# A layernorm, gathered-attention and FP4 feed-forward layer on eight cores: prologue reordered, feed-forward blocks 8-8-6, statistics of x on ScalarE

## The chip, the cores and the metric

One Trainium2 chip, eight NeuronCores. Each core runs the same program on two of the sixteen sequences (2 x 2048 rows of 1024 values) and holds its own copy of all weights; the cores don't talk to each other. The metric is the device time of one launch in microseconds, taken on the slowest core. Time before: 1516.9 us, median of three runs (1501.25, 1516.9, 1519.84).

## The reference

```python
def fp4_quant_dequant(x):                    # blocks of 16 along the last dimension
    scale = max(max|block| / 6, 1e-12)
    return nearest of {0, .5, 1, 1.5, 2, 3, 4, 6} to block / scale, times scale
xn = layernorm(x)
qkv = xn @ Wqkv + bqkv                       # 16 heads of 64
# rows are taken in the order of `mapping`; each block of 64 queries attends to the
# 64 keys of its own segment (every 4th of 256 positions, masked beyond the sequence)
attn = softmax(q k' / 8) v, heads joined, @ Wproj + bproj
gate, y = fp4(xn) @ fp4(w_gate).T, fp4(xn) @ fp4(w_up).T     # 1024 -> 2816
ffn = fp4(silu(gate) * y) @ fp4(w_down).T                    # 2816 -> 1024
out = x + attn + ffn
```

The FP4 values are rebuilt in bf16, so TensorE multiplies bf16 throughout.

## The kernel before, in words

Everything is written engine by engine, each engine's instructions in a fixed order with semaphores between them. There is no scheduler: the order in the file is the order on the chip. PE is TensorE, DVE VectorE, ACT ScalarE, POOL GpSimd, SP SyncE. A tile is 128 rows; a core has NTT = 32 of them.

**Prologue.** POOL issues the weight loads (f32 in HBM, bf16 in SBUF: Wk, Wq, Wv, Wp) and gathers the rows of x that serve as keys ("k", 0 to 7) and as queries ("q", 0 to 31). DVE takes mean and variance (`norm_stats`, `norm_aggr`), POOL the power -1/2 (`norm_scale`), ACT applies it (`apply`), PE transposes (`turn_x`), ACT copies the transpose out (`untwist_x`). PE makes the keys of sequence 0 (`keys`, 8 fills), the queries of the first two tiles (`queries`, 4 fills) and the values (`values`, 8 fills). ACT writes keys and values to DRAM, from where POOL gathers them for each tile (`gather_k`, `gather_v`). Between these, DVE and ACT quantise the first NPRO = 11 pieces ("chunks") of the feed-forward weights, for which SP loads the rows.

**Slots.** One slot `j` for each tile. PE: `scores(j)`, `weigh(j-1)`, two `queries` fills, one `turn_x`, two `project(j-2)` fills, `more_fills(j)` (keys and values of sequence 1, from the list MORE), `turn_a(j-1)`. DVE: `score_max`, `score_sub`, the sums and the division of the attention (`attend_out`), the statistics of a later tile, and one or two weight chunks. A chunk costs DVE `w_absmax`, `w_scale`, `w_recip`, `w_divide`, and one chunk later `w_round`, `w_rescale`; it costs ACT two passes (`quant`), SP a load and a store or a DMA transpose. CHUNKS lists them: w_down first, in pieces of 768 columns, then rows of w_gate and w_up of 1024. The slots 0 to 27 hold 49 chunks: 21 slots with two, 7 with one.

**Feed-forward.** The 2816 inner columns are cut into three blocks of PB = 9, 9 and 4 times 128. A unit is (tile, block): PE runs gate and up (`L938`, `L946`, in chunks UCH of 384 or 512 columns, eight matmuls each), and four units later (LAG) `down` (`L966`). ACT does silu and the copy out of PSUM, DVE the product, the block maxima and the quantisation with ACT's two passes (`hki`, `hc`) between, SP the DMA transpose `hqT`. The blocks 0 and 1 are quantised in the slots. The weights of block 2 are quantised late, during the first units: 12 chunks (LATE), one every three units, in DVE's `l_pre`, `l_divide`, `l_post` and one ACT step. Until they are there, the first NSHORT = 20 tiles run two units only; their block 2 is held and runs between the units of the last twelve tiles, with x read back from DRAM (`stash`, `xqH`). Each group of units adds its sum to `out` by a DMA with addition. For each tile x is loaded again (`xb`), normalised and quantised one to two tiles ahead: `x_stats` and `x_aggr` on DVE, `x_scale` (three small operations) on POOL, `x_norm` on ACT, `x_pre` on DVE, `x_cells` and `x_centres` on ACT, `x_round` and `x_rescale` on DVE, a DMA transpose `xqT`.

The order of the slots and units hangs on a few tables; the lines that matter:

```python
PB = [9, 9, 4]
NPRO = 11
CHUNK_END = [min(NCH, NPRO + ((j + 1) * (NCH - NPRO) + 27) // (NTT - 4)) for j in range(NTT)]
LATE_AT = [2 + 3 * c for c in range(NLATE)]
NSHORT = 20
```

## Time and profile before

| | |
|---|---|
| median of three runs | 1516.9 us |
| lowest, highest run | 1501.25, 1519.84 us |
| span of the profiled execution, slowest core | 1489.1 us (all cores 1478.9 to 1489.1) |
| PE busy | 1332.8 us, 90% |
| DVE busy | 1169.1 us, 79% |
| ACT busy | 924.2 us, 62% |
| POOL busy | 390.4 us, 26% |
| mean granted TensorE clock, this core | 0.972 |

The span runs from the first to the last instruction of the profiled execution. A time of its own is not given for that execution; the runs lie 12 us (lowest) to 31 us (highest) above its span, the median 27.8 us. The page gives busy times of each engine; matmul ends are modelled, so a busy PE is not PE at its peak. The stages on the profiled core: prologue up to the first slot at 120 us, slots to 549 us, feed-forward from 549 us to the end.

### The profile page before, as it was taken

The numbers are of one execution on the slowest core, as the hardware profiler recorded it, in microseconds if no ns is written. First come the engines' busy times: TensorE is split into PE (matmuls) and PEld (weight loads), VectorE is DVE, ScalarE is ACT, GpSimd is POOL, SyncE is SP. The second block draws the span as 40 slices with busy tenths as digits, with TensorE's granted clock in tenths as the row PEclk, the third lists the DMA queues.
The fourth block names the chain that finished last, engine by engine and source line by source line (L and its number), as shares of the span: only waits on it lengthen the run. The fifth ranks groups of instructions, "written<-read, shape, count | busy, mean of one in ns | idle before, by whom it ended". The sixth has DMA issues, their size and how long they took to land.

```text
span 1489.1 us, 29531 instructions; the slowest of 8 cores (1478.9 to 1489.1 us)
## 1 busy us (share of the span) xinstructions
PE 1332.8 (90%) x9681; PEld 746.0 (50%) x9681; DVE 1169.1 (79%) x1689; ACT 924.2 (62%) x1354; POOL 390.4 (26%) x473
## 2 busy tenths in 40 slices
PE   1753999988888789999999999999999999999996
PEld 0322555555555545555555555555555555555552
DVE  4547687999999867999999999988577777776753
ACT  2635786777777754666666666665465566556553
POOL 6324343555554320212112122121111111111000
PEclk9975999999999999999999999999999999999999
DMA  9967567999999669787777786767466665565735
GB/s 210 212 185 213 154 216 214 234 215 222 234 226 219 163 161 155 147 135 142 128 171 124 146 150 123 154 110 148 94 108 120 107 112 111 107 117 110 118 66 80
DMA packets 257998, 229.29 MB, mean 154 GB/s; under 512 B 204724, under 2 KB 210484, under 8 KB 257592
## 3 DMA queue, kind: packets, MB, share of 16 engines
q1 hardware_dynamic: 221792, 115.91, 37.2%
q0 software_dynamic: 28128, 90.33, 32.1%
q10 hardware_dynamic: 7928, 21.17, 3.7%
...
HBM read 128.22 MB, written 75.53 MB: 137 GB/s over the span
## 4 chain that ended last, share of the span: by engine, by line
PE 67%; issue 10%; ACT 8%; DVE 6%; DMA 6%; SPq 1%; POOL 1%; ACTq 0%; DVEq 0%; POOLq 0%
PE acc L966 19%; PE psPV L946 19%; PE psS L938 13%; PE psT L938 6%; PE acc L802 3%; DMA Wv_sb<-Wqkv 3%; PE acc L856 3%; ACT wki L977 2%; ACT wc L981 1%; ACT xnT L1002 1%; DMA xgk<-xin,xidx 1%; PE acc L788 1%; DVE smax L1313 1%; SPq L477 1%; ACT po L1061 1%
## 5 line engine op out<-in xcount | busy, mean ns | idle before, releaser
L946 PE MATMUL psPV<-wuT,xqT 128*128 128x384 bf16 (+1 forms) x1632 | 304.9, 330 | 0.0
L966 PE MATMUL acc<-wdT,hqT 128*128 128x512 bf16 x1152 | 258.9, 379 | 3.7 <-ACT pp L1191 2.2
L946 PEld LDWEIGHTS psPV<-wuT,xqT 128*128 128x128 bf16 x1632 | 160.1, 98 | 111.5 <-issue 1.4
L938 PE MATMUL psS<-wgT,xqT 128*128 128x384 bf16 (+1 forms) x1112 | 208.6, 331 | 2.7 <-ACT sg L1233 2.7
L966 PEld LDWEIGHTS acc<-wdT,hqT 128*128 128x128 bf16 x1152 | 112.4, 98 | 135.0 <-issue 5.5
L1237 ACT COPY su<-psPV 128x384 f32<-128x384 f32 (+1 forms) x224 | 111.3, 497 | 99.5 <-PE psPV L946 98.8
L1203 ACT ACTIVATE hki<-sg 128x1152 int16<-128x1152 f32 (+1 forms) x96 | 94.2, 982 | 105.2 <-DVE sg L1537 105.2
L938 PEld LDWEIGHTS psS<-wgT,xqT 128*128 128x128 bf16 x1112 | 108.8, 98 | 85.8 <-issue 3.4
L633 POOL TENSOR_SCALAR xr<-xst 128x1 f32<-128x1 f32 x32 | 7.3, 229 | 483.2 <-DVE xst L1352 482.4
L722 POOL DMA_DIRECT2D out<-pp x52 | 52.6, 1012 | 302.5 <-ACT pp L1191 245.0
L802 PE MATMUL acc<-xnT,Wq_sb 128*128 128x256 bf16 x1024 | 122.8, 280 | 7.6 <-issue 5.1
L856 PE MATMUL acc<-Wp_sb,atT 128*128 128x512 bf16 x512 | 128.5, 396 | 0.0
L1507 DVE TENSOR_TENSOR sg<-sg,su 128x1152 f32<-128x1152 f32 (+1 forms) x96 | 108.2, 1127 | 20.6 <-ACT su L1237 20.6
L1512 DVE TENSOR_SCALAR hc<-hc 128x1152 uint16<-128x1152 uint16 (+1 forms) x96 | 38.7, 403 | 96.9 <-ACT hc L1214 96.7
L1537 DVE TENSOR_TENSOR sg<-sg,hrc 128x1152 f32<-128x1152 f32 (+1 forms) x96 | 108.7, 1133 | 6.9
L802 PEld LDWEIGHTS acc<-xnT,Wq_sb 128*128 128x128 bf16 x1024 | 100.5, 100 | 23.2 <-issue 8.4
L1233 ACT ACTIVATE sg<-psS 128x384 f32<-128x384 f32 (+1 forms) x150 | 76.0, 507 | 57.0 <-PE psS L938 56.8
L1518 DVE TENSOR_TENSOR hc<-hc,hsc 128x1152 bf16<-128x1152 f16 (+1 forms) x96 | 108.2, 1127 | 0.1
L1515 DVE TENSOR_REDUCE ham<-sg 128x72 f32<-128x1152 f32 (+1 forms) x96 | 107.9, 1124 | 0.1
L1214 ACT ACTIVATE hc<-hki 128x1152 f16<-128x1152 int16 (+1 forms) x96 | 94.1, 980 | 9.9 <-ACT hki L1203 0.4
L603 POOL DMA_INDIRECT Kb<-kd,kgi x64 | 65.8, 1028 | 117.9 <-DVE smax L1313 89.9
L938 PE MATMUL psT<-wgT,xqT 128*128 128x384 bf16 (+1 forms) x520 | 95.6, 327 | 0.0
...
## 6 DMA issues: line engine op xcount, KB each, us to landing
...
```

The lines of the kernel that those rows point to most:

```text
L802: m = pe.matmul(a[:, 256 * i:256 * (i + 1)], Wq_sb[:, k, 128 * c:128 * (c + 1)], xnT[pair % 2][:, k, :], start=(k == 0), stop=(k == NKC - 1))
L856: m = pe.matmul(a[:], atT[j % 2][:, c, :], Wp_sb[:, c, 512 * oc:512 * (oc + 1)], start=False, stop=(c == NKC - 1))
L938: m = pe.matmul(psG[g % 3][:, 0:iw], xq[:, k, :], wgT[p][:, k, i0:i0 + iw], start=(k == 0), stop=(k == NKC - 1))
L946: m = pe.matmul(psV[g % 3][:, 0:iw], xq[:, k, :], wuT[p][:, k, i0:i0 + iw], start=(k == 0), stop=(k == NKC - 1))
L966: m = pe.matmul(psD[oc], hqT[u % 4][:, k, :], wrows, start=(u == G_START[n] and k == 0), stop=(u == G_LAST[n] and k == PB[p] - 1))
L1203: h_k.inc(act.activation(hki[:, 0:hw], sg[u % 2][:, 0:hw], AF.Copy, scale=QS14, bias=-0.5))
L1214: h_vh.inc(act.activation(hc[u % 2][:, 0:hw].bitcast(FP16), hki[:, 0:hw], AF.Copy, scale=C_MUL, bias=C_ADD))
L1237: copy_ev.inc(act.copy(su[s % 2][:, i0:i0 + iw], psV[g % 3][:, 0:iw]))
L1507: h_mul.inc(dve.tensor_mul(h, h, su[u % 2][:, 0:16 * nb]))
L1515: h_am.inc(dve.tensor_reduce(ham[:, 0:nb], blocks(h), AX.X, ALU.max, apply_absolute_value=True))
L1518: h_out.inc(dve.tensor_tensor(blocks(w.bitcast(BF16)), blocks(w.bitcast(FP16)), spread(hsc[b % 2][:, 0:nw], nw), ALU.mult))
L1537: h_v.inc(dve.tensor_tensor(blocks(h), blocks(h), spread(hrc[:, 0:nb], nb), ALU.mult))
```

## The change

1. **Blocks.** PB becomes 8, 8, 6, gate and up run in chunks of 512 (blocks 0, 1) and 384 (block 2). Fewer weights are quantised ahead: 16 chunks of w_down (1024 wide) and 32 of gate and up, 48 in place of 60. Block 2's share grows from 12 late chunks to 20 (12 of 1024 columns, 8 of 768), one every 2.5 units, with two load buffers; NSHORT becomes 28, so four tiles run all three units and each is followed by seven held ones. The read-back of x has three buffers.
2. **Slots.** A table CHUNK_IN says how many chunks each slot holds: 40 over 28 slots, 12 with two and 16 with one. The fills of sequence 1 (values first, now) stand in slots 3 to 14, one or two in each. The k tiles 4 to 7 are turned in slots 2 to 5, not 0 and 1.
3. **Prologue.** NPRO is 8. Order of the loads: Wk with the k rows behind its first two pieces, then q 0 and 1, Wv, Wq, Wp. PE makes values before queries. SP starts weight rows only after Wk has landed. Statistics of k come before any chunk on DVE. Values have eight staging buffers. Both first key gathers and value gathers are issued ahead of slot 0.
4. **Statistics of x** in the feed-forward, from tile 2 on: ACT sums x (`x_sums`), POOL makes the mean, ACT sums the squares of x minus mean (`x_squares`), POOL makes scale and shift (`x_spread`). DVE's two `bn_stats` and `bn_aggr` go. `x_norm` moves one unit later on ACT, `x_pre` to the end of the unit on DVE, `down_out` ahead of `x_centres`.

```diff
-PB = [9, 9, 4]
-OFFB = [0, 9, 18]
+PB = [8, 8, 6]
+OFFB = [0, 8, 16]
...
-NPRO = 11
-CHUNK_END = [min(NCH, NPRO + ((j + 1) * (NCH - NPRO) + 27) // (NTT - 4)) for j in range(NTT)]
+NPRO = 8
+CHUNK_IN = [2, 1, 1, 1, 1, 1, 2, 1, 2, 1, 2, 1, 2, 1, 2, 2, 1, 2, 1, 2, 1, 2, 1, 2, 1, 2, 1, 1]
...
-LATE = [(k, r) for r in range(OFFB[2], NIC) for k in ("g", "u")] + [("d", r) for r in range(0, NKC, 2)]
+LATE = [(k, r) for r in range(OFFB[2], NIC) for k in ("g", "u")] + [("d", r) for r in range(NKC)]
...
-LATE_AT = [2 + 3 * c for c in range(NLATE)]
+LATE_AT = [2 + (5 * c) // 2 for c in range(NLATE)]
-NSHORT = 20
+NSHORT = 28
...
-MORE = [("kt", 1, hp) for hp in range(HP)] + [("v", 1, kt, oc) for kt in range(4) for oc in range(2)]
+MORE = [("v", 1, kt, oc) for kt in range(4) for oc in range(2)] + [("kt", 1, hp) for hp in range(HP)]
+MORE_IN = [0, 0, 0, 1, 1, 1, 1, 2, 1, 2, 1, 2, 1, 2, 1]
...
+                sync.wait_ge(ld_wk.h, 16 * NKC)
...
+                def x_sums(t):
+                    act.wait_ge(xld[t % 2].h, 16 * (t // 2 + 1))
+                    act.wait_ge(x_vh.h, t)
+                    if t >= 4:
+                        act.wait_ge(x_mn.h, t - 3)
+                    x_sum.inc(act.activation(xki[:].bitcast(BF16), xb[t % 2][:], AF.Identity,
+                                             accum_out=xst[t % 2][:, 0:1]))
+
+                def x_squares(t):
+                    act.wait_ge(x_mn.h, t - 1)
+                    x_sq.inc(act.activation(xki[:].bitcast(BF16), xb[t % 2][:], AF.Square,
+                                            bias=xr[t % 2][:, 3:4], accum_out=xst[t % 2][:, 1:2]))
...
+                def x_mean(t):
+                    pool.wait_ge(x_sum.h, t - 1)
+                    x_mn.inc(pool.tensor_scalar(xr[t % 2][:, 3:4], xst[t % 2][:, 0:1], -1.0 / D, None, ALU.mult))
+
+                def x_spread(t):
+                    ss, o = xst[t % 2], xr[t % 2]
+                    pool.wait_ge(x_sq.h, t - 1)
+                    pool.wait_ge(x_n.h, t - 1)
+                    x_e.inc(pool.tensor_scalar(o[:, 2:3], ss[:, 1:2], 1.0 / D, 1e-5, ALU.mult, ALU.add))
+                    pool.wait_ge(x_e.h, t + 1)
+                    x_p.inc(pool.tensor_tensor(o[:, 0:1], o[:, 2:3], mhalf[:], ALU.pow))
+                    pool.wait_ge(x_p.h, t + 1)
+                    x_rs.inc(pool.tensor_scalar(o[:, 1:2], o[:, 3:4], o[:, 0:1], None, ALU.mult))
```

**Order on POOL at the start of the program, before** (xgk and xg are gathered rows of x, lnr the scale of a row; the three small operations on lnr are one `norm_scale`):

```order
L640 DMA Wk_sb<-Wqkv 128x1024 x4
L587 DMA xgk_51<-xin,xidx 128x1024
...
L645 DMA Wk_sb<-Wqkv 128x1024 x4
L595 DMA xgk_55<-xin,xidx 128x1024
L595 DMA xgk_56<-xin,xidx 128x1024
L649 DMA Wq_sb<-Wqkv 128x1024 x4
...
L653 DMA Wq_sb<-Wqkv 128x1024 x4
...
L595 DMA xgk_57<-xin,xidx 128x1024
L595 DMA xgk_58<-xin,xidx 128x1024
L659 DMA rows<-bvp 2x1024
L661 DMA Wv_sb<-Wqkv 128x1024 x8
```

The same place in the changed kernel:

```order
L669 DMA Wk_sb<-Wqkv 128x1024 x2
L602 DMA xgk_51<-xin,xidx 128x1024
...
L669 DMA Wk_sb<-Wqkv 128x1024 x6
...
L610 DMA xgk_55<-xin,xidx 128x1024
...
L610 DMA xgk_56<-xin,xidx 128x1024
...
L685 DMA rows<-bvp 2x1024
L669 DMA Wv_sb<-Wqkv 128x1024 x8
...
L669 DMA Wq_sb<-Wqkv 128x1024 x4
L610 DMA xgk_57<-xin,xidx 128x1024
L610 DMA xgk_58<-xin,xidx 128x1024
L669 DMA Wq_sb<-Wqkv 128x1024 x4
```

Wv has moved ahead of the eight pieces of Wq and of the rows for q 2 and 3.

**Order on ACT in one short tile of the feed-forward, before** (hki and hc are the two passes over h, xki and xc those over x, pp the sum that goes to `out`, the silu and copy pairs left out):

```order
L1203 ACTIVATE hki<-sg_137 128x1152
L1073 ACTIVATE xki<-xb_134 128x1024
L1214 ACTIVATE hc_157<-hki 128x1152
L1079 ACTIVATE xc_136<-xki 128x1024
L1191 COPY pp_156<-acc 128x512 x2
...
L1068 ACTIVATE xb_133<-xb_133,xr_129 128x1024
L1203 ACTIVATE hki<-sg_138 128x1152
L1214 ACTIVATE hc_158<-hki 128x1152
```

And in the changed kernel:

```order
L1249 ACTIVATE hki<-sg_142 128x1024
L1119 ACTIVATE xki<-xb_138 128x1024
L1263 ACTIVATE hc_164<-hki 128x1024
L1237 COPY pp_162<-acc 128x512 x2
L1125 ACTIVATE xc_140<-xki 128x1024
...
L1109 ACTIVATE xki,xst_133<-xb_139 128x1024
L1249 ACTIVATE hki<-sg_143 128x1024
L1114 ACTIVATE xki,xst_133<-xb_139,xr_135 128x1024
L1263 ACTIVATE hc_165<-hki 128x1024
L1101 ACTIVATE xb_139<-xb_139,xr_135 128x1024
```

L1109 is `x_sums`, L1114 `x_squares`: the second stands between the two passes over h of the tile's second unit, and `x_norm` (L1068, now L1101) has gone from in front of them to behind.

**Order on DVE around the statistics, before** (from the second unit's division by the scale, through the first unit of the next tile, up to `x_pre`):

```order
L1507 TENSOR_TENSOR sg_138<-sg_138,su_140 128x1152
L1512 TENSOR_SCALAR hc_157<-hc_157 128x1152
L1515 TENSOR_REDUCE ham<-sg_138 128x72
L1518 TENSOR_TENSOR hc_157<-hc_157,hsc_149 128x1152
L1347 BN_STATS xst_128<-xb_134 128x6
L1348 BN_STATS xst_128<-xb_134 128x6
L1524 TENSOR_SCALAR hsc_150<-ham 128x72
L1352 BN_AGGR xst_128<-xst_128 128x2
...
L1388 TENSOR_TENSOR lrow<-lrow,lrc 128x1024
L1357 TENSOR_REDUCE wam<-xb_134 128x64
```

And in the changed kernel:

```order
L1567 TENSOR_TENSOR sg_142<-sg_142,su_144 128x1024
L1572 TENSOR_SCALAR hc_165<-hc_165 128x1024
L1575 TENSOR_REDUCE ham<-sg_142 128x64
L1578 TENSOR_TENSOR hc_165<-hc_165,hsc_157 128x1024
L1582 TENSOR_SCALAR hsc_156<-ham 128x64
L1588 RECIPROCAL hrc<-hsc_156 128x64
L1593 TENSOR_TENSOR sg_142<-sg_142,hrc 128x1024
L1409 TENSOR_REDUCE wam<-xb_138 128x64
L1413 TENSOR_SCALAR xsc_128<-wam 128x64
L1415 RECIPROCAL wrc<-xsc_128 128x64
L1417 TENSOR_TENSOR xb_138<-xb_138,wrc 128x1024
L1445 TENSOR_TENSOR lrow_151<-lrow_151,lrc 128x1024
```

The three statistics instructions are gone, and `x_pre` (the maxima of x at L1357, now L1409) stands ahead of the late chunk's step, no longer behind it.

## Rows read from the trace of the kernel before

**Rows 1.** Windows of the stages: length, busy time by engine, clock, DMA share, GB/s.

```profile
0.00:155.00 155.00, 70.99 (x523) 41.15 (x523) 85.28 (x160) 73.87 (x94) 68.36 (x111) 0.82 0.84 199
...
350.00:508.00 158.00, 128.51 (x1632) 83.22 (x1631) 149.56 (x217) 121.22 (x163) 76.00 (x76) 0.97 0.97 218
...
675.00:1037.00 362.00, 362.00 (x2047) 200.08 (x2045) 328.88 (x415) 234.04 (x345) 70.67 (x78) 1.00 0.74 142
1037.00:1450.00 413.00, 413.00 (x2176) 212.72 (x2175) 287.48 (x445) 235.64 (x381) 54.29 (x68) 1.00 0.59 106
```

**Rows 2.** Chain of waits in the prologue: start, length, what.

```profile
40.05 39.59 DMA Wv_sb<-Wqkv
```

**Rows 3.** Timeline of PE, first fill of values: start, length, idle before.

```profile
80.09 0.59 PE L785 MATMUL acc<-rows,sel 128*128 128x512 bf16 x1 [9.67 <-DMA Wv_sb<-Wqkv]
```

**Rows 4.** Timeline of DVE: the score maxima of slots 0, 2, 16, 19, 20 and 28.

```profile
120.54 1.23 DVE L1313 TENSOR_REDUCE smax<-psS 128x16 f32<-128x1024 f32 x1
...
155.20 1.23 DVE L1313 TENSOR_REDUCE smax<-psS 128x16 f32<-128x1024 f32 x1 [5.25 <-PE psS L823]
...
349.35 1.23 DVE L1313 TENSOR_REDUCE smax<-psS 128x16 f32<-128x1024 f32 x1 [0.67 <-PE psS L823]
...
391.95 1.22 DVE L1313 TENSOR_REDUCE smax<-psS 128x16 f32<-128x1024 f32 x1
...
401.82 1.22 DVE L1313 TENSOR_REDUCE smax<-psS 128x16 f32<-128x1024 f32 x1 [0.30 <-PE psS L823]
...
507.52 1.23 DVE L1313 TENSOR_REDUCE smax<-psS 128x16 f32<-128x1024 f32 x1 [1.81 <-PE psS L823]
```

**Rows 5.** Timeline of PE: two starts of slots without idle time between, and a fill.

```profile
400.71 0.59 PE L818 MATMUL psS<-rows,sel 128*128 128x512 bf16 x2
...
411.13 0.59 PE L818 MATMUL psS<-rows,sel 128*128 128x512 bf16 x2
...
193.18 1.89 PE L775 MATMUL acc<-xnTk,Wk_sb 128*128 128x512 bf16 x8
```

**Rows 6.** Timeline of PE in the feed-forward: down of a unit, then gate and up.

```profile
1093.96 4.05 PE L966 MATMUL acc<-wdT,hqT 128*128 128x512 bf16 x18
1097.84 1.46 PE L938 MATMUL psS<-wgT,xqT 128*128 128x384 bf16 x8
1099.14 1.46 PE L946 MATMUL psPV<-wuT,xqT 128*128 128x384 bf16 x8
```

**Rows 7.** First gate of the feed-forward and last down of the program, on PE.

```profile
549.07 1.46 PE L938 MATMUL psS<-wgT,xqT 128*128 128x384 bf16 x8
...
1475.79 1.89 PE L966 MATMUL acc<-wdL,hqT 128*128 128x512 bf16 x8 [0.84 <-ACT pp L1191]
```

**Rows 8.** Groups by shape on DVE: busy, mean ns of one, idle before.

```profile
L1537 DVE TENSOR_TENSOR sg<-sg,hrc 128x1152 f32<-128x1152 f32 x64 | 86.7, 1355 | 4.6
L1347 DVE BATCH_NORM_STATS2 xst<-xb 128x6 f32<-128x512 f32 x32 | 22.0, 688 | 0.6 <-DMA xb<-xin 0.6
L1388 DVE TENSOR_TENSOR lrow<-lrow,lrc 128x1024 f32<-128x1024 f32 x12 | 14.6, 1218 | 0.0
```

**Rows 9.** Timeline of DVE in a short tile: the wait for hc, x_pre, the next product.

```profile
805.11 0.46 DVE L1512 TENSOR_SCALAR hc<-hc 128x1152 uint16<-128x1152 uint16 x1 [0.96 <-ACT hc L1214]
...
814.36 1.21 DVE L1357 TENSOR_REDUCE wam<-xb 128x64 f32<-128x1024 f32 x1
...
817.85 1.35 DVE L1507 TENSOR_TENSOR sg<-sg,su 128x1152 f32<-128x1152 f32 x1
```

**Rows 10.** Timeline of ACT in the same tile.

```profile
801.84 1.16 ACT L1203 ACTIVATE hki<-sg 128x1152 int16<-128x1152 f32 x1 [1.77 <-DVE sg L1537]
802.91 1.04 ACT L1073 ACTIVATE xki<-xb 128x1024 int16<-128x1024 f32 x1
...
812.92 1.24 ACT L1068 ACTIVATE xb<-xb,xr 128x1024 f32<-128x1024 f32 x1 [1.17 <-POOL xr L637]
```

**Rows 11.** Groups by shape: a table load on ACT, the last small operation of x_scale on POOL.

```profile
L1233 ACT ACT_TABLE_LOAD x1 | 1.3, 1283 | 0.0
...
L637 POOL TENSOR_SCALAR xr<-xst,xr 128x1 f32<-128x1 f32 x32 | 40.4, 1262 | 5.8 <-POOL xr L635 5.8
```

More of the change, by code:

```diff
@@ L51, with query_and_key, turned_in, applied_in @@
 NKT = 8
+def query_and_key(j, q):
+    tiles = [("q", q)] if q < NTT else []
+    return tiles + ([("k", j + 2)] if 2 <= j < 6 else [])
+def turned_in(j):
+    return query_and_key(j, j + 4)
+def applied_in(j):
+    return [("q", 4), ("q", 5)] if j == 0 else turned_in(j + 1)
+def normed_in(j):
+    first = {0: [("q", 4), ("q", 5)], 5: [("q", 10), ("q", 11)]}
+    if j in first:
+        return first[j]
+    return turned_in(j + 1) if j < 5 else turned_in(j + 2)
 def norm_order():
     order = [("k", i) for i in range(4)] + [("q", j) for j in range(4)]
-    order += [("q", 4), ("k", 4), ("k", 5), ("q", 5), ("k", 6), ("k", 7)]
-    order += [("q", j) for j in range(6, NTT)]
+    for j in range(NTT):
+        order += turned_in(j)
     return {e: n for n, e in enumerate(order)}
@@ L374, in build_nc @@
         kt_st = mksem("kt_st")
-        v_st = [mksem(f"v_st{i}") for i in range(4)]
+        v_st = [mksem(f"v_st{i}") for i in range(8)]
         z_st = mksem("z_st")
@@ L872, in _ @@
                     keys(0, hp)
-                for f in range(4):
-                    queries(0, f)
-                turn_x(("q", 2))
-                for kt in range(2):
+                for kt in range(4):
                     values(0, kt, 0)
                     values(0, kt, 1)
+                turn_x(("q", 2))
+                for f in range(2):
+                    queries(0, f)
                 turn_x(("q", 3))
-                for kt in range(2, 4):
-                    values(0, kt, 0)
-                    values(0, kt, 1)
+                for f in range(2, 4):
+                    queries(0, f)
                 for j in range(NTT + 1):
+                    turns = turned_in(j) if j < NTT else []
                     if j < NTT:
@@ L1145, in _ @@
                     pair = j // 2 + 1
-                    if pair < NT and j >= 2:
+                    if pair < NT and j >= 1:
                         query_out(pair, 2 * (j % 2))
@@ L1203, in _ @@
                         h_k.inc(act.activation(hki[:, 0:hw], sg[u % 2][:, 0:hw], AF.Copy, scale=QS14, bias=-0.5))
+                    for t in range(2, NTT):
+                        if s == FIRST_OF[t - 2] + 1:
+                            x_squares(t)
                     for t in xt:
@@ L1215, in _ @@
                                                 scale=C_MUL, bias=C_ADD))
+                    for n in range(NSHORT):
+                        if s == G_LAST[n] + LAG + 1:
+                            down_out(n)
+                    for t in range(2, NTT):
+                        if s == FIRST_OF[t - 2] + 1:
+                            x_norm(t)
                     for t in xt:
@@ L1242, in _ @@
                         if s == FIRST_OF[t - 2]:
-                            x_norm(t)
+                            x_sums(t)
             @blk.vector
@@ L1411, in _ @@
                 vst_ok.inc(dve.memset(vst[3][:, :, 64:65], 1.0))
+                for i in range(4):
+                    norm_stats(("k", i))
+                    norm_aggr(("k", i))
                 dve.wait_ge(ld_mr.h, 16)
                 mk_f.inc(dve.tensor_scalar(mrf[:], mri[:], -2047.0, 0.0, ALU.add, ALU.max))
-                chunk(0)
                 dve.wait_ge(mk_f.h, 1)
@@ L1491, in _ @@
                 for s in range(0, NU + 2):
-                    for t in range(2, NTT):
-                        if s == FIRST_OF[t - 2] + 1:
-                            x_pre(t)
                     u = s - 1
@@ L1499, in _ @@
                     post = 0 <= b < NU
-                    xt = [t for t in range(2, NTT) if s == FIRST_OF[t - 2]]
                     xr_ = [t for t in range(2, NTT) if s == FIRST_OF[t - 1]]
@@ L1537, in _ @@
                         h_v.inc(dve.tensor_tensor(blocks(h), blocks(h), spread(hrc[:, 0:nb], nb), ALU.mult))
+                    for t in range(2, NTT):
+                        if s == FIRST_OF[t - 2] + 1:
+                            x_pre(t)
                     for c in range(NLATE):
```

381 lines of the change are left out of this document (192 added, 189 removed).

## The prediction

> **What bounds the kernel now.** I read the page for the stages, then windows for each stage [rows 1], then the timelines of PE and DVE where one waits for the other.
>
> The feed-forward, from the first gate at 549 us to the last down at 1476 us [rows 7], is PE's: in the windows 675 to 1037 and 1037 to 1450 PE is busy in all of the 362 and 413 us, at full clock [rows 1]. Nothing that DVE or ACT gives up there saves time. What matters is only whether they stay below PE's pace, and DVE is near it: 328.88 of 362 us, 91% [rows 1].
>
> The slots are DVE's. From 350 to 508 us DVE is busy 149.56 of 158 us, PE 128.51 [rows 1]. The maxima of slot 19 start at 391.95 and of slot 20 at 401.82, 9.87 us for a slot with one chunk. Slots 16 to 19 hold three pairs and this single: 401.82 - 349.35 = 52.47 us, so a slot with two chunks takes (52.47 - 9.87) / 3 = 14.2 us [rows 4]. PE alone needs 411.13 - 400.71 = 10.42 us for a slot, and 1.9 us more for each extra fill [rows 5]. The DMA share of 0.97 in that window is full too, but DVE's starts are hardly ever held by a transfer there, so I take it as a companion, not as the bound.
>
> The prologue is DMA's. PE is busy 71 of the first 155 us at a mean clock of 0.82 [rows 1]. Wv lands at 79.6 us [rows 2], and PE, with keys and queries long made, sits idle for 9.67 us before the first value [rows 3]. Slot 0 begins on DVE at 120.5 us and slot 2 only at 155.2 [rows 4], since keys, values and the turned rows for them come late.
>
> **Prologue and slots 0 and 1.** Until Wv lands, the queues have carried (read from the kernel's list of loads, f32 as read) Wk, Wq, Wv at 4.2 MB, eight gathers at 0.52 MB, and 5.3 MB of weight rows, stores of chunks, zeros and keys: 22.1 MB in 78 us, 3.5 us for a MB. In the changed order only Wk, six gathers and Wv stand before it, with 4.6 MB of the rest: 16.2 MB, so I place Wv at about 59 us in place of 79.6. From there the path is no longer one transfer but a chain through three engines. The eight fills of values take PE from 59 to about 77 (from 80 to 95 before for six of them). ACT puts chunks 2, 3 and 4 between their copies, and DVE gives the statistics of q 2 only after chunk 5, which needs ACT's part of chunk 4: about 84. Then POOL, `apply`, ACT's part of chunk 5, DVE's chunk 6, the statistics of q 3: `apply` of q 3 ends near 97, the last two query fills near 104, and DVE has chunk 7 to end before its first maxima: 110 in place of 120.5. Wq lands at 88 by the same rate and is just hidden. Slot 0 (two chunks, 14.5 us) and slot 1 (one, 12) replace 34.7 us, since both gathers of keys and values are issued ahead. Slot 2 then starts at 136.5 in place of 155.2: **-18.5 us**. Bounds: if the later stores and gathers hold the values up as before, -5; if the query chain hides behind the values, -28. I stay at the value worked out.
>
> **Slots 2 to 15.** Before, 349.35 - 155.20 = 194.2 us [rows 4]. Now slot 2 has one chunk and a k tile to turn, 11.2. Slots 3 to 5 have one chunk, one fill and a k tile: PE 10.4 + 1.9 + 0.5 = 12.8, DVE about 9.9 + 1.5, so 13 each. Slots 6 to 13 alternate: two chunks with one fill (DVE 14.2, PE 12.3), one chunk with two fills (DVE 9.9, PE 14.2). If PE can run on while DVE is at its second chunk, a pair costs PE's 26.5; if every slot waits for its slower engine, 28.4. I take 27: four pairs, 108. Slots 14 and 15 have two chunks, 28. Sum 186: **-8 us** (bounds 0 and -12).
>
> **Slots 16 to 27.** Before 507.52 - 349.35 = 158.2 us for nine slots with two and three with one [rows 4]. Now six and six: 6 x (14.2 + 9.9) = 144.6; with PE's 10.4 in the single ones 147.6. I take 146: **-12 us** (bounds -8 and -14). The four last slots and the way to the first gate, 549.07 - 507.52 = 41.6 us, hold no more chunks before or after: 0.
>
> **Feed-forward, PE.** 18 matmuls of 512 take 1097.84 - 1093.96 = 3.88 us, 0.216 each, and a chunk of eight of 384 takes 1.30 [rows 6]. A unit of nine was 3.88 + 6 x 1.30 = 11.68, one of four 24 x 0.216 = 5.18: 64 x 11.68 + 32 x 5.18 = 913. Now a unit of eight is 48 x 0.216 = 10.36, one of six 12 x 0.216 + 4 x 1.30 = 7.79: 64 x 10.36 + 32 x 7.79 = 912. **-1 us**. The last unit is half as large again in the chain gate, DVE, ACT, DVE, transpose, down, with less of other work to cover it: **+2 us**.
>
> **Feed-forward, DVE and ACT.** The cover of everything that is added is PE's time, and for a short tile that falls from 23.37 to 20.72 us. DVE was busy 328.88 / (362 / 23.37) = 21.2 us a tile [rows 1]. Off go the two statistics and their sum, 2 x 0.60 (start to start) + 0.13, and the eight passes over h (L1537 and its like) shrink from 1355 ns by 0.13 each, the length of L1388 being 1218 [rows 8], with some 0.15 more in small operations. On comes a late chunk every 1.25 tiles in place of every 1.5, 4.7 us each: +0.6. Sum 21.2 - 1.3 - 1.0 - 0.15 + 0.6 = 19.3 of 20.72, 93% in place of 91%.
>
> The idle 1.4 us must hold what DVE waits. It waits for `hc` where nothing lies between its division and its rounding: 0.96 us before L1512, when x_cells (1.04) stood between ACT's two passes [rows 9, 10]. Now x_squares stands there in the tile's second unit. No row shows an activation with an accumulator. The nearest are 1.04 us (xki) and 1.24 us (xb, with scale and shift) [rows 10]; I take 1.2 each, and up to twice that as the far end. DVE then waits about 2.1 us less whatever late work stands there (1.1 to 3.8 us in seven or eight of ten units), 0.5 us a tile on average. In the other unit x_pre, 817.85 - 814.36 = 3.49 us [rows 9], now covers x_cells. With 0.7 us of the small waits inside its own chains, DVE comes to 20.7 to 21.0 us a tile for the 15 tiles with wide late chunks, against PE's 20.72, and to 20.1 for the ten tiles of narrow ones. ACT comes to some 16 us a tile (+2.4 for the sums and squares, +0.5 for `down_out` and late work, less the narrower passes), 77%. PE's buffers (three banks, two copies of h, four units to down) let DVE lag by some 6 us before a gate or a down is late. The deficit, 15 x 0.2 = 3 us, is partly swallowed: **+3 us** (bounds 0 and +30, one us a tile). The longer way of the scale, ACT, POOL (three operations, the last 1262 ns [rows 11]) and ACT, ends near 6.3 us into a unit where DVE asks for x after 8: covered. Nothing on SP or in the groups with held units comes near PE: DVE is busy 287 of 413 us there and is 4.6 of 7.79 us in a held unit of six.
>
> **Sum**, against the profiled execution: -18.5 - 8 - 12 - 1 + 2 + 3 = -34.5, span 1489.1 to 1454.6. The median lies 27.8 us over that span; I carry this over: 1516.9 - 34.5 = **1482 us**, 2.3% less. From 2% on (30 us, under 1486.6 or over 1547.2) a measurement of this kernel tells a change.
>
> **Rivals.**
> 1. *The feed-forward turns to DVE and ACT.* DVE has 0 to 0.3 us a tile too little by my own count; if an accumulating activation costs twice, or the small waits add up, a tile takes 21.7 and 28 of them add 28 us. 1482 - 3 + 28 = 1507, no change. For it: 93% busy with two more ACT passes in its loop. Against: DVE is at 97% or more of whole stretches in the slots with no harm but its own length.
> 2. *The transfers bind the prologue as before.* Wv comes sooner, but Wq, Wp, the gathers and 1024 wide chunk rows are the same bytes, and slot 2 moves by 5 us only: 1482 + 13 = 1495. Against: PE's idle 9.67 us was for Wv alone.
> 3. *It gains more.* Slot 2 at 126.5, pairs of slots at PE's or DVE's bare pace, no lag in the feed-forward: 1482 - 10 - 7 - 3 = 1462.
> 4. *Table loads in the loop, slower.* If Square has no place in the table with Silu, every tile from 2 on switches twice: 1283 ns each [rows 11], 2.57 us a tile, all on the way from DVE's division to its rounding and to the next silu. DVE's loop goes from 21.0 to 23.6 us, and 28 short tiles cost 28 x 2.85 = 80 in place of 3: 1482 + 77 = **1559 us**. It decides as soon as one switch a tile sits in that loop, for DVE has under 0.3 us to give. For it: the profile has no Square. Against: Identity, Copy and Silu ran through the feed-forward with one load, so simple functions share a table. The Trainium skill ("ScalarE: Activation LUTs", section on table sets) says that cheap functions are in every set and that a switch is about 2.7 us with its drain; the trace agrees as far as Copy and Identity go. By that price the estimate for this case would be about 1640, were Square not one of the cheap ones.
> 5. *The held units.* Seven in a row of 7.79 us with an addition to `out` each; before, some stood 5.18 us apart and PE did not wait, so I give it nothing of its own.
>
> **Chances.** Forecast 0.52 (1466 to 1500, about two thirds of it under 1486.6), rival 1 0.17, rival 2 0.08, rival 3 0.16, rival 4 0.07. Faster 0.35 + 0.16 = 0.5, within 2% 0.17 + 0.17 + 0.08 = 0.43 with rounding, slower 0.07. The range 1450 to 1522 leaves out rival 4 and the outer parts of rivals 1 and 3; the forecast's own part is 1466 to 1500.
>
> **What would show it.** First value fill near 59 us, maxima of slot 0 near 110 and of slot 2 near 136. Slots 16 to 27 in 146 us with DVE still the busiest. First gate near 511 us. In the short tiles down to down 20.7 us twice over two units, DVE 93% busy, x_sums and x_squares 1.0 to 1.3 us each. Two table loads in all. The forecast is wrong if PE shows idle time in the short tiles (rival 1, rival 4 if with loads), if slot 2 starts after 145 us (rival 2), or if the pairs of slots 6 to 13 take over 28.4 us.

## The result: slower, and the profile after

The changed kernel takes 1544.05 us (median of 4 runs, 1537.11 to 1550.9) against 1513.4 for the kernel before on the same chip: ratio 1.024, 95% interval 1.016 to 1.032. It is slower, by 2.4%; the interval leaves open whether by more or less than 2%. 1482 was forecast. Some executions hold the cores of one die back, whatever the kernel; such runs are left out of every ratio, and where a profile shows such a die, the text names the cores that are read.

The profiles show more of a difference than the times do. The time of a run lies 1.5 to 1.7 us above the span of its slowest core in every run that has both. The profiled execution of the changed kernel is one of the four timed ones, 1540.6 us of span for 1542.18. The profiled one of the kernel before, 1489.1, was quicker than each of its four timed runs. So the slowest cores of the two profiles are 51.5 us apart and the timed medians 30.7. The stages below are compared between profiles.

The page of the changed kernel, on core 7 (first line: the span; second: busy time by engine):

```profile
span 1540.6 us, 28507 instructions; the slowest of 8 cores (1515.0 to 1540.6 us)
...
PE 1342.4 (87%) x9169; PEld 701.3 (46%) x9169; DVE 1127.4 (73%) x1579; ACT 983.5 (64%) x1419; POOL 381.4 (25%) x511
```

The same windows as in [rows 1] (the last one shorter), with the same columns:

```profile
0.00:155.00 155.00, 66.37 (x463) 38.15 (x467) 76.22 (x128) 64.28 (x79) 58.78 (x98) 0.83 0.87 192
350.00:508.00 158.00, 126.33 (x1593) 82.21 (x1592) 136.82 (x199) 114.56 (x154) 75.46 (x81) 0.95 0.95 208
675.00:1037.00 362.00, 353.78 (x1627) 158.90 (x1626) 321.77 (x419) 264.02 (x383) 65.14 (x102) 1.00 0.79 148
1037.00:1170.00 133.00, 130.57 (x606) 59.12 (x605) 112.89 (x149) 96.34 (x141) 22.46 (x36) 1.00 0.80 149
```

In the third, PE was busy for all of the 362 us before. Now 8.2 of them are idle, though DVE, which I had watched, is less busy than it was. The stages are told apart by the score maxima, which open each slot. Timeline of DVE, slots 0, 2, 6, 16 and 31 (start, length, idle before):

```profile
117.25 1.23 DVE L1367 TENSOR_REDUCE smax<-psS 128x16 f32<-128x1024 f32 x1
...
157.00 1.22 DVE L1367 TENSOR_REDUCE smax<-psS 128x16 f32<-128x1024 f32 x1 [7.71 <-PE psS L857]
...
235.24 1.22 DVE L1367 TENSOR_REDUCE smax<-psS 128x16 f32<-128x1024 f32 x1 [9.47 <-PE psS L857]
...
376.07 1.22 DVE L1367 TENSOR_REDUCE smax<-psS 128x16 f32<-128x1024 f32 x1 [2.63 <-PE psS L857]
...
557.96 1.22 DVE L1367 TENSOR_REDUCE smax<-psS 128x16 f32<-128x1024 f32 x1 [1.56 <-PE psS L857]
```

Before, slot 2 began at 155.20 and slot 16 at 349.35 [rows 4]. Read so on all eight cores, the medians in us are as follows (the expectations quote some of these stages from fewer cores, so 78.7 for 79.2, 979.8 for 979.5 and 965.7 for 965.8). The last column but one is the span less the start of slot 31: the way into the feed-forward and the feed-forward. The forecast's own start of slot 2 (136.5) and stages stand beside them, the start of slot 0 was to be 110:

| stage | before | forecast | after | stats_ahead | apply_last | combined |
|---|---|---|---|---|---|---|
| slot 0 starts | 121.7 | 110 | 117.8 | 120.2 | 115.0 | 118.0 |
| slot 2 starts | 157.8 | 136.5 | 156.8 | 155.3 | 147.2 | 142.8 |
| slots 2 to 5 | 54.4 | 50.2 | 79.2 | 52.4 | 61.8 | 52.7 |
| slots 6 to 15 | 133.1 | 136 | 140.4 | 138.0 | 139.3 | 137.8 |
| slots 16 to 27 | 157.0 | 146 | 149.0 | 144.9 | 148.1 | 149.2 |
| slot 31 to the end | 952.5 | 956.5 | 979.5 | 975.7 | 978.0 | 956.1 |
| span | 1483.2 | - | 1532.7 | 1491.4 | 1503.0 | 1467.0 |

(952.5 + 4, the forecast's terms for the feed-forward, is its 956.5; stats_ahead is read on cores 0 to 3.) Two stages carry the loss: slots 2 to 5 with 25 us, the feed-forward with 27. The 18.5 us that were to be gained ahead of slot 2 came to 1.

**Slots 1 to 5.** What a slot looks like now, slot 4 on core 7. DVE takes the statistics of two tiles at the end of slot 3, then waits 8.6 us for the scores:

```profile
183.70 0.69 DVE L1357 BATCH_NORM_STATS2 lnst<-xg 128x6 f32<-128x512 f32 x1
...
186.08 0.40 DVE L1363 BATCH_NORM_AGGREGATE lnst<-lnst 128x2 f32<-128x12 f32 x2
195.08 1.23 DVE L1367 TENSOR_REDUCE smax<-psS 128x16 f32<-128x1024 f32 x1 [8.60 <-PE psS L857]
```

POOL's first and last small operation of that tile's scale:

```profile
186.50 0.24 POOL L637 TENSOR_SCALAR lnr<-lnst 128x1 f32<-128x1 f32 x1 [4.41 <-DVE lnst L1363]
...
187.63 0.27 POOL L641 TENSOR_SCALAR lnr<-lnst,lnr 128x1 f32<-128x1 f32 x1 [0.18 <-POOL lnr L639]
```

ACT, which stands still for that scale, and then copies what PE had long made:

```profile
188.04 1.24 ACT L1022 ACTIVATE xn<-xg,lnr 128x1024 bf16<-128x1024 f32 x1 [4.71 <-POOL lnr L641]
189.19 1.05 ACT L1094 COPY po<-acc 128x512 f32<-128x512 f32 x2
```

And PE, which waits for that copy, for a free bank:

```profile
189.90 0.45 PE L819 MATMUL acc<-rows,sel 128*128 128x512 bf16 x1 [4.95 <-ACT po L1094]
```

The tile is not needed in this slot. It is turned in the next one. But its `apply` stands on ACT ahead of the copies of this slot, and its statistics at the end of DVE's slot, so every copy waits for DVE, POOL and ACT in turn. Before, and from slot 6 on, the statistics are a slot older.

The wait costs more than its idle time. The fill of values behind it runs slowly:

```profile
190.14 3.54 PE L822 MATMUL acc<-Wv_sb,xnTk 128*128 128x512 bf16 x8
```

A fill took 1.89 us before [rows 5]. Windows of slots 2 to 5, before (core 3) and after (core 7), columns as above, the granted clock third from the end:

```profile
155.00:213.00 58.00, 55.32 (x640) 33.78 (x633) 44.63 (x75) 41.95 (x62) 20.34 (x28) 1.00 0.59 184
157.00:235.00 78.00, 58.02 (x585) 36.08 (x580) 42.96 (x68) 42.41 (x57) 27.85 (x40) 0.83 0.47 139
```

PE was busy 55 of 58 us at full clock, and is busy 58 of 78 at 0.83.

**Feed-forward.** In unit 10 SP issues three transposes in a row (start, length of the issue, what):

```profile
681.56 1.22 SPq L549 DMA_TRANSPOSE hqT<-hc  x1
683.59 1.22 SPq L557 DMA_TRANSPOSE xqT<-xc  x1
684.90 9.25 SPq L575 DMA_TRANSPOSE wgT<-lc  x1
694.24 0.99 SPq L511 DMA_DIRECT2D lrow<-wg  x1
```

The third holds the queue for 9.25 us, and the one of x, issued at 683.59, lands 14.1 us later:

```profile
xqT<-xc SPq DMA_TRANSPOSE x1, 14.1
```

PE is there first. Timeline of PE, three of its waits in the short tiles, one for a held unit, and the last but one down:

```profile
609.51 3.57 PE L971 MATMUL psT<-wgT,xqT 128*128 128x512 bf16 x8 [7.50 <-DMA xqT<-xc]
697.93 2.90 PE L971 MATMUL psS<-wgT,xqT 128*128 128x512 bf16 x8 [3.52 <-DMA xqT<-xc]
...
1122.43 1.89 PE L971 MATMUL psT<-wgT,xqT 128*128 128x512 bf16 x8 [2.43 <-DMA xqT<-xc]
1236.51 1.46 PE L971 MATMUL psT<-wgT,xqH 128*128 128x384 bf16 x8 [1.57 <-DMA xqH<-xq_dram]
...
1520.51 4.79 PE L999 MATMUL acc<-wdL,hqT 128*128 128x512 bf16 x12 [6.99 <-DMA hqT<-hc]
```

On this core there are five waits for xqT after the first, together 10.0 us, and six for xqH, 7.0 us. Here too the matmuls behind a wait are slow: eight of 512 take 3.57 us behind the first one (granted clock 0.50 from 609.5 to 613 us) and 2.90 behind the second, 1.89 otherwise. Before, on core 3, two waits at the start of the feed-forward, 2.71 us for ACT and 1.50 for wdT, were the only ones over 1.2.

### The profile page after: what moved, and what is told of

The parts are those of the page before. It is cut to its first block, busy times and chain, and to the rows that moved or that the text cites. A ratio compares the mean times of both kernels' runs of the same rounds, so it can differ in the third digit from the quotient of the medians.

```text
span 1540.6 us, 28507 instructions; the slowest of 8 cores (1515.0 to 1540.6 us)
## 1 busy us (share of the span) xinstructions
PE 1342.4 (87%) x9169; PEld 701.3 (46%) x9169; DVE 1127.4 (73%) x1579; ACT 983.5 (64%) x1419; POOL 381.4 (25%) x511
## 4 chain that ended last, share of the span: by engine, by line
PE 32%; issue 26%; DVE 16%; ACT 11%; DMA 11%; POOL 1%; SPq 1%; ACTq 1%; DVEq 1%; POOLq 0%
PE acc L999 8%; PE psPV L979 8%; PE psS L971 5%; PE psT L971 3%; DMA wgT<-lc 2%; PE acc L836 2%; DMA Wv_sb<-Wqkv 2%; PE acc L890 2%; DVE wam L1409 2%; ACT hc L1263 1%; PE acc L822 1%; DMA Kb<-kd,kgi 1%; ACT wki L1010 1%; ACT wc L1014 1%; DVE sg L1593 1%
## 5 line engine op out<-in xcount | busy, mean ns | idle before, releaser
L979 PE MATMUL psPV<-wuT,xqT 128*128 128x512 bf16 (+1 forms) x1088 | 254.5, 377 | 0.0
L971 PE MATMUL psS<-wgT,xqT 128*128 128x512 bf16 (+1 forms) x728 | 170.8, 378 | 7.9 <-DMA xqT<-xc 7.9
L1291 ACT COPY su<-psPV 128x512 f32<-128x512 f32 (+1 forms) x192 | 106.4, 554 | 55.5 <-PE psPV L979 55.3
L1567 DVE TENSOR_TENSOR sg<-sg,su 128x1024 f32<-128x1024 f32 (+1 forms) x96 | 107.6, 1121 | 43.3 <-ACT su L1291 43.1
L1249 ACT ACTIVATE hki<-sg 128x1024 int16<-128x1024 f32 (+1 forms) x96 | 95.2, 992 | 44.9 <-DVE sg L1593 44.9
L1593 DVE TENSOR_TENSOR sg<-sg,hrc 128x1024 f32<-128x1024 f32 (+1 forms) x96 | 108.7, 1132 | 7.2 <-DVE hrc L1588 0.5
L1578 DVE TENSOR_TENSOR hc<-hc,hsc 128x1024 bf16<-128x1024 f16 (+1 forms) x96 | 108.1, 1126 | 0.1
L1575 DVE TENSOR_REDUCE ham<-sg 128x64 f32<-128x1024 f32 (+1 forms) x96 | 107.8, 1123 | 0.3
L1237 ACT COPY pp<-acc 128x512 f32<-128x512 f32 x120 | 67.0, 585 | 52.6 <-PE acc L999 51.0
L1367 DVE TENSOR_REDUCE smax<-psS 128x16 f32<-128x1024 f32 x32 | 39.1, 1222 | 81.6 <-PE psS L857 81.5
L1263 ACT ACTIVATE hc<-hki 128x1024 f16<-128x1024 int16 (+1 forms) x96 | 94.0, 980 | 6.3 <-ACT hki L1249 1.3
```

Of the source, the lines that this page charges most:

```text
L971: m = pe.matmul(psG[g % 3][:, 0:iw], xq[:, k, :], wgT[p][:, k, i0:i0 + iw], start=(k == 0), stop=(k == NKC - 1))
L979: m = pe.matmul(psV[g % 3][:, 0:iw], xq[:, k, :], wuT[p][:, k, i0:i0 + iw], start=(k == 0), stop=(k == NKC - 1))
L1249: h_k.inc(act.activation(hki[:, 0:hw], sg[u % 2][:, 0:hw], AF.Copy, scale=QS14, bias=-0.5))
L1263: h_vh.inc(act.activation(hc[u % 2][:, 0:hw].bitcast(FP16), hki[:, 0:hw], AF.Copy, scale=C_MUL, bias=C_ADD))
L1291: copy_ev.inc(act.copy(su[s % 2][:, i0:i0 + iw], psV[g % 3][:, 0:iw]))
L1567: h_mul.inc(dve.tensor_mul(h, h, su[u % 2][:, 0:16 * nb]))
```

## The experiments

Theory A: in slots 0 to 5 the chain above is the loss. Theory B: the feed-forward loses to the order of SP's queue and of the units, not to a short engine. The rivals are those of the prediction, the first (DVE and ACT) above all.

**stats_ahead.** Statistics and scale a slot ahead everywhere, q 4 and q 5 ahead of the loop. On POOL the gathers of q 5, q 6 and k 4 move up with them.

```diff
 def normed_in(j):
-    first = {0: [("q", 4), ("q", 5)], 5: [("q", 10), ("q", 11)]}
-    if j in first:
-        return first[j]
-    return turned_in(j + 1) if j < 5 else turned_in(j + 2)
+    return turned_in(j + 2)
...
```

> The changed kernel with the statistics and the scale of each tile taken a slot before its apply in all slots (q 4 and q 5 ahead of slot 0), as slots 6 and later have it. Theory A (in slots 0 to 5 statistics on DVE, scale on POOL and apply on ACT of the same tile stand in one slot, a chain on which PE's turn waits): slots 2 to 6, 78.2 us after the change and 57.6 before, come back to 58 to 62 us; the maxima of slot 31 start at 533 to 540 us in place of 558; the kernel takes 18 to 24 us less than the changed one, about 1522 us. Rival (the fills and the k tiles themselves, or transfers, bind these slots): slots 2 to 6 stay over 72 us and the kernel gains under 6 us.

On cores 0 to 3 slots 2 to 5 take 52.4 us, 13.1 each, and slot 31 begins at 516.1, 38 us sooner than in the changed kernel and 15 sooner than before. The timed ratio to the kernel before is 1.014, interval 0.984 to 1.044, from two runs: no verdict by itself. The stage is clear: 51.2 to 58.2 us on the eight cores against 78.0 to 79.5 in the changed kernel. The slots that carried the loss show on core 3:

```profile
152.06 1.22 DVE L1362 TENSOR_REDUCE smax<-psS 128x16 f32<-128x1024 f32 x1
...
165.95 1.23 DVE L1362 TENSOR_REDUCE smax<-psS 128x16 f32<-128x1024 f32 x1 [3.16 <-PE psS L851]
...
204.55 1.23 DVE L1362 TENSOR_REDUCE smax<-psS 128x16 f32<-128x1024 f32 x1 [2.52 <-PE psS L851]
```

Slots 0 and 1 got only some 5 us shorter (34.4 in place of 39.1). `apply` of q 4 came at 119 on core 3, the gather of q 6 is issued behind it, and DVE waited 8.14 us for that gather.

**scale_first and apply_last** ask which link of the chain costs. The first puts POOL's scale ahead of its gathers' waits, the second moves only ACT's applies of slots 1 to 5 to the end of the slot, statistics left where they were:

```diff
...
-                    if nexts and 2 <= j < 6:
-                        apply(nexts[0])
...
                     if j >= 1:
                         untwist_a(j - 1)
+                    if 1 <= j < 6:
+                        for e in nexts:
+                            apply(e)
```

> The changed kernel with POOL's scale of the tile in slots 1 to 5 issued ahead of its two waits for the gathers of the next slot. If in theory A the gathers' waits on POOL hold the scale, slots 2 to 6 fall from 78.7 to 65 to 72 us. If the scale comes late because the statistics do (they stand at the end of DVE's slot), slots 2 to 6 stay within 2 us, or get longer as the gathers are later.

> The changed kernel with the applies of slots 1 to 5 moved to the end of ACT's slot, so that copies out of PSUM and the untwist of the attention no longer stand behind them. If what costs is ACT's order (PE waits for copies held behind an apply), slots 2 to 6 fall from 78.7 to 60 to 66 us with the statistics still in the same slot. If the chain itself (statistics, scale, apply, turn) sets the slot, they stay over 74.

scale_first: 85.2 us for slots 2 to 5, worse by 6; with this edit the gathers stand behind the wait for the statistics. apply_last: 61.8 us, and slots 0 and 1 take 32.2 in place of 39.1. So 17 of the 25 us lost in slots 2 to 5, and 7 in slots 0 and 1, come from the place of `apply` on ACT. (Slot 2 begins 10 us sooner, but 3 of them lie ahead of slot 0, where this edit changes nothing: with the same prologue slot 0 began at 112.6 to 117.8 in the runs here.) The rest, 61.8 to 52.4 us, is gone in stats_ahead, and so comes with the late statistics or with the gathers that moved with them. Core 3, ACT in slot 3: the applies stand behind the last copy and wait for nothing.

```profile
177.28 1.01 ACT L1043 COPY atT<-psT 128x1024 bf16<-128x1024 bf16 x1 [0.56 <-ACT vst L1065]
178.19 1.25 ACT L1022 ACTIVATE xn<-xg,lnr 128x1024 bf16<-128x1024 f32 x1
```

**late_odd and late_even** shift the late chunks so that their transposes stand in odd units only (never beside the transpose of x) or in even ones only. SP issues a transpose three units behind its LATE_AT, so even values give odd units. The change has half and half. late_odd is below; late_even has 3 in the place of the first 2.

```diff
-LATE_AT = [2 + (5 * c) // 2 for c in range(NLATE)]
+LATE_AT = [2 + 2 * ((5 * c) // 4) for c in range(NLATE)]
```

> The changed kernel with the late chunks' places moved to even units only, so that their transposes stand in odd units, never in a unit that also issues the transpose of x. Theory B (a late transpose behind that of x on SP's queue, 9.25 us for its issue and 14.1 us until xqT lands, makes the gate wait): PE's idle time for xqT in the short tiles, 10 us, falls to under 3 and the kernel takes 6 to 10 us less. Rival (xqT lands late because of the two additions to out on POOL's queue, 1 MB at the same time): the waits stay, under 3 us gained.

> The changed kernel with every late chunk's transpose in an even unit, behind the transpose of x on SP's queue (the opposite of late_odd; the chunks come as often). Theory B: where half of them stood there and the feed-forward (maxima of slot 31 to the end) took 979.8 us against 965.7 with none there, it takes 990 to 1000 now, and the waits for xqT in the short tiles add up to about twice the 10 us. Rival (late_odd's gain came from something else in the new places, such as DVE's turn): within 5 us of 980 or below.

Slot 31 to the end: 965.8 us with none beside x, 979.5 with half, 1004.0 with all. In late_odd the waits for xqT after the first, 4 to 10 us a core in the changed kernel, are gone on all eight cores. PE on core 4 is busy throughout the window again:

```profile
675.00:1037.00 362.00, 362.00 (x1679) 164.12 (x1678) 332.34 (x435) 276.25 (x399) 69.65 (x108) 1.00 0.87 156
```

That is 14 us back, and its rival is out. It is a reading of the stage (964.5 to 972.0 us on the eight cores, 972.8 to 985.3 in the changed kernel); by its time late_odd is no better than the changed kernel, ratio to before 1.032 (1.022 to 1.043). late_even overshot what I expected (1000 at most), and not by waits for xqT: after the first they came to 13 us on core 7, not to twice 10. Two of its waits, one of each kind:

```profile
904.58 3.53 PE L971 MATMUL psS<-wgT,xqT 128*128 128x512 bf16 x8 [3.99 <-DMA xqT<-xc]
...
1044.86 3.61 PE L999 MATMUL acc<-wdT,hqT 128*128 128x512 bf16 x16 [1.16 <-ACT pp L1237]
```

The second kind is ACT's: it comes late with its copies. Theory B alone does not explain it; the next four runs ask about the loop of DVE and ACT.

**x_on_dve** puts the statistics of x back on DVE in the changed kernel, and with them `x_norm` and `x_pre` at their old places. **before_x_act** is the kernel before with only that part of the change (`down_out` stays where it was). Both edits move the statistics and these places together, so they price the whole part.

> The changed kernel with the statistics of x in the feed-forward back on DVE (two bn_stats and the sum, scale and apply as before the change). Theory B (PE waits for xqT because its transposes land late on SP's queue, not because DVE or ACT lack time): from the first gate to the last down the time stays within 6 us of the changed kernel's, with PE idle at the same kind of places, the xqT waits. Theory of the prediction's first rival (two more passes on ACT between DVE's division and rounding hold the loop): the feed-forward takes 15 to 30 us less.

> The kernel before with only the last part of the change: ScalarE takes the sums and squares of x from tile 2 on, and x_pre moves to the end of DVE's unit. If PE sets the feed-forward's pace and DVE and ACT have room, the time stays within 0.3% of the kernel before (1513 us). If the two passes on ACT hold DVE's rounding, PE shows idle time in the short tiles and the kernel is 10 us or more slower. If relief of DVE is worth time, it is 5 us or more faster.

x_on_dve fell far outside both theories: the feed-forward takes 1015.9 us, 36 more, ratio to before 1.059 (1.048 to 1.070), with PE waiting for ACT's copies and DVE busy 328.21 of 362 us, 91%, on core 3:

```profile
675.00:1037.00 362.00, 341.25 (x1539) 151.13 (x1537) 328.21 (x447) 214.01 (x294) 78.58 (x80) 0.98 0.73 139
```

before_x_act is what the kernel before is: 951.3 us against 952.5, ratio 1.011 (0.999 to 1.023), which settles nothing below 2%; but on its slowest core PE has no wait over 0.8 us in the short tiles after that for the first xqT. So with blocks of nine the move to ACT brings the feed-forward nothing, and with blocks of eight taking it back costs 36 us. Whether it is DVE's share of the work or the places of `x_norm` and `x_pre` that cost this, no run separates.

**squares_twice and squares_odd** do x_squares twice in each tile, in the changed kernel and in late_odd.

```diff
+                            act.wait_ge(x_mn.h, t - 1)
+                            x_dup.inc(act.activation(xki[:].bitcast(BF16), xb[t % 2][:], AF.Square,
+                                                     bias=xr[t % 2][:, 3:4], accum_out=xst[t % 2][:, 2:3]))
+                            act.wait_ge(x_dup.h, t - 1)
                             x_squares(t)
```

> The changed kernel with the pass x_squares on ScalarE done twice in each tile from 2 on, 1.33 us more on ACT between DVE's division and its rounding (one result thrown away, output unchanged). If ACT and DVE have room in the short tiles (theory B; DVE is busy 321.77 of 362 us there) the feed-forward takes under 4 us more. If the loop through ACT and DVE is at PE's pace already (the prediction's first rival, and how x_on_dve came out 30 us slower), 28 tiles pay most of it: 15 to 35 us more.

> late_odd with x_squares done twice: 1.33 us more a tile on ACT where no late transpose stands in front of a gate. squares_twice cost 24 us of feed-forward (979.8 to 1004.0) with the late transposes as the change has them. If that cost came from the xqT chain having no slack (an x tile that is ready 1.33 us later lands behind a late transpose), the feed-forward is within 6 us of late_odd's 965.7. If the loop of DVE and ACT is itself at PE's pace, it is 15 us or more longer, 981 or above.

Cost: 24.5 us (979.5 to 1004.0) and 27.5 us (965.8 to 993.3). A pass takes 1143 + 195 ns (below), over 28 short tiles 37 us. So of each 1.33 us added to ACT, 1.0 came out at the end in squares_odd, where no late transpose is in the way: the loop has some 0.3 us a tile to give. Timeline of PE in squares_odd, core 5; this wait returns in many of the short tiles, 21.9 us apart in place of 20.7:

```profile
741.93 3.61 PE L1000 MATMUL acc<-wdT,hqT 128*128 128x512 bf16 x16 [1.04 <-ACT pp L1238]
763.86 3.61 PE L1000 MATMUL acc<-wdT,hqT 128*128 128x512 bf16 x16 [1.04 <-ACT pp L1238]
```

**ffn_places** adds to late_odd: the last two wdT transposes a unit later, each xqH loaded a unit sooner, and the seven held units of the last tile ahead of its own three.

> The changed kernel with four places in the feed-forward altered, each read at its own place: late chunks in even units (as in late_odd), the last two wdT transposes issued in unit 3 in place of 2, each xqH loaded one unit sooner, and the seven held units of the last tile put ahead of its own three. Theory B (each wait is an order on SP's queue or in the units, no engine is short): against late_odd the wait for the first xqT, 7.25 us, falls under 4, the four waits for xqH, 1.2 to 1.7 us each, under 0.5, and the wait for the last hqT, 5.2 us, under 2; the feed-forward takes 8 to 14 us less than late_odd's and 18 to 28 less than the changed kernel's. Rival (latency of the chain gate, DVE, ACT, DVE sets these, the units being shorter than before): they stay within 1 us each and 3 us are gained.

On cores 0 to 3, 957.1 us, 8.7 less than late_odd; the timed ratio to before is 1.014 (1.003 to 1.025). No wait for xqH over 0.5 us is left on cores 0 and 1. Two of the four did not come out as expected. At tile 2's first gate PE still waits 5.6 and 6.0 us there (the profile puts the wait on core 0 down to ACT's silu, the one on core 1 to xqT), and the last tile's hqT is waited for 4.5 and 4.7.

**combined** is ffn_places with stats_ahead and an earlier q 4; **combined2** takes the statistics of q 2, 3 and 4 one chunk sooner.

> ffn_places and stats_ahead together, and q 4 taken sooner (gathered behind Wq, statistics behind chunk 6, apply ahead of the last two query fills), so that the gather of q 6 is issued about 12 us sooner. Theories A and B together: slot 2 starts near 148 on an undisturbed core, slots 2 to 6 take 52 us, maxima of slot 31 near 508, the feed-forward 955 us or less from there; the spans fall to about 1465, 1.5% under the kernel before. If A and B are not additive (both draw on the same DMA time), the spans stay near 1480, within 0.5% of the kernel before.

> combined with the statistics of q 2, 3 and 4 one chunk sooner on DVE and ACT's part of chunk 6 ahead of the last two query fills. The gather of q 2 has landed and PE's 10.7 us before q 2's turn and DVE's 10.7 us before chunk 6's rounding shrink: maxima of slot 0 near 110 in place of 116.7, slot 2 near 135 in place of 141.4, spans 5 to 7 us less than combined's 1467 (median of the cores). If the loads of Wq or the chunks' stores bind the prologue in place of this order, under 2 us.

combined against the kernel before: ratio 0.987 (0.982 to 0.993). combined2: 0.985 (0.977 to 0.993). Both intervals lie below 1, about 1.4% faster than before, which is less than the 2% that the prediction asks for. By the ratios 0.987 and 0.985 over 1.024 they are, as an estimate, some 4% under the changed kernel. The two cures add up: in combined, slots 2 to 5 take 52.7 us and slot 31 to the end 956.1. Slots 0 and 1 take 24.7 us in place of 39.1. combined2 brought slot 0 to 105 on cores 0 to 3, but slot 2 only to 138: what slot 0 gained, slot 1 mostly gave back (DVE waits 6.84 us for the gather of q 6 on core 2). The forecast's 110 for slot 0 was within reach of the change, in another order. The first xqT still costs 8.6 us in combined, core 3:

```profile
560.72 3.52 PE L969 MATMUL psT<-wgT,xqT 128*128 128x512 bf16 x8 [8.59 <-DMA xqT<-xc]
```

## Why the prediction was wrong

**The step that failed first is "Slots 3 to 5 ... 13 each".** It added up each engine's work in a slot and took the larger sum. Where `apply` stands on ACT and how old its statistics are was visible in `normed_in` and `applied_in`, and the trace had the durations; I did not follow the tile through the three engines. Shown by stats_ahead, where 13.1 us each is what the same work takes once the chain is cut, and by apply_last, for 17 of the 25 us. The same chain took the 12 us by which slots 0 and 1 missed their forecast: 39.1 us in place of 26.5, 32.2 in apply_last and 24.7 in combined. PE's sum took full clock for granted as well, and in slots 2 to 5 the granted clock was 0.83.

**Prologue.** Wv's landing was nearly right. Timeline of PE, the first value and q 2's turn:

```profile
62.22 0.59 PE L819 MATMUL acc<-rows,sel 128*128 128x512 bf16 x1 [12.73 <-DMA Wv_sb<-Wqkv]
...
93.66 1.01 PE L778 MATMUL psT<-ident,xn 128*128 128x128 bf16 x8 [10.84 <-ACT xn L1022]
```

62 in place of 59, against 80.09 before [rows 3]. But slot 0 came at 117.8, 8 late, through the query chain that the forecast named and mis-sized (combined2: 105 with that chain sooner). Rival 2, transfers as the bound, is out as the reason, since other orders of the same transfers brought slot 2 to 142.8 and 138. Its number for slot 2 was near by luck.

**Slots 6 to 27.** 140.4 and 149.0 us for 136 and 146: sizes off by 3 and 2%. On cores 0 to 2 of late_even they took 136.0 to 136.5 and 145 to 146, so pairs at 27 us were right. The 146 was right by two errors. CHUNK_IN gives slots 16 to 27 five slots with two chunks and seven with one, not six and six; by the forecast's own rates that is 5 x 14.2 + 7 x 10.4 = 144, and the slots were 1 to 2 us slower than these rates. The 8 us to be gained in slots 2 to 15 were not there to gain: 194.2 was read on core 3, the median of the cores before is 187.5, and combined, with the chain cut, takes 190.4.

**"Nothing on SP or in the groups with held units comes near PE"** is the second failed step. I had read SP's queue for what it issues, not for how long an issue holds it. It cost 14 us by the late transposes (shown by late_odd and late_even), and some 9 more by the places that ffn_places changed. Rival 5, the held units, was given nothing: PE waits 7.0 us for them. The tail's +2 was 7 for one wait alone, against 0.8 to 2.0 us at that place before; 4 to 5 of it are left in ffn_places and combined.

**DVE and ACT (+3, and rival 1).** The balance was right: 332.34 of 362 us busy in late_odd are 19.0 us a tile, where 19.3 was worked out, and x_sums and x_squares take 1.3 us each where 1.2 was taken. The small room for more in the loop, forecast as about none, is some 0.3 us by squares_odd. So rival 1 did not happen, but it stood one pass away: it is what x_on_dve and squares_twice show. What remains of the feed-forward in combined over the kernel before, 956.1 to 952.5, is close to the +4 of the forecast, though not made up as forecast: 4 to 9 us of it are the first xqT. The loss of 27 us is 14 + 9 + 4.

**Rival 4, table loads.** It did not happen: one load for Identity and one at the first Silu. Groups on ACT:

```profile
L1114 ACT ACTIVATE xki<-xb,xr 128x1024 bf16<-128x1024 f32 x30 | 34.3, 1143 | 0.9 <-POOL xr L656 0.9
L1109 ACT ACTIVATE xki<-xb 128x1024 bf16<-128x1024 f32 x30 | 32.8, 1092 | 0.0
...
L1109 ACT ACTIVATION_READ_ACCUMULATOR xki<-xb 128x1 f32 x30 | 6.7, 224 | 0.0
L1114 ACT ACTIVATION_READ_ACCUMULATOR xki<-xb,xr 128x1 f32 x30 | 5.9, 195 | 0.0
L1136 ACT ACT_TABLE_LOAD x1 | 1.3, 1283 | 4.9 <-DVE mhalf L1462 4.9
L1287 ACT ACT_TABLE_LOAD x1 | 1.3, 1283 | 0.0
```

The statement that cheap functions are in every set (the Trainium skill, "ScalarE: Activation LUTs", section on table sets) holds here, and for Square too: 30 passes of Identity with a sum and 30 of Square stand between Silus without a load.

**The last step of the sum.** "The median lies 27.8 us over that span; I carry this over" failed too. It is no cost of the kernel: a run takes 1.5 to 1.7 us more than its slowest core, and the profiled execution had been quicker than the timed runs. Against the span the forecast missed by 86 us (1454.6, measured 1540.6), against the time by 62.

**The slower side.** It had 7%, all of it on table loads. It came about by two orders that the code already showed, neither of them among the rivals.

**Left open.** Why the same kernel runs slots 6 to 15 in 150 us on some dies and in 136 on others. And why the first xqT lands late: moving the wdT transposes behind it did not help. The traces point to POOL's copy of x into `out`. In the changed kernel, core 7, it is issued just ahead of the transpose, which lands after 10.0 us; in x_on_dve, core 3, it is issued behind it, and the transpose lands after 3.2:

```profile
598.96 1.03 POOL L764 DMA_DIRECT2D out<-xin  x1
599.29 1.22 SPq L557 DMA_TRANSPOSE xqT<-xc  x1
...
593.75 1.22 SPq L557 DMA_TRANSPOSE xqT<-xc  x1
594.78 0.99 POOL L762 DMA_DIRECT2D out<-xin  x1
```

It is so on all 56 cores of before, before_x_act, x_on_dve, the changed kernel, late_odd, ffn_places and combined. On the 36 where the copy goes first, PE starts 6.7 to 11.8 us after the transpose was issued; on the 20 where it goes 1 us or more behind, at most 5.6 us after, or without a wait. No run moves the copy by itself, so this is not shown to be the cause.
